# A ring of gathered rows: 24 chunks instead of 16, with the relay of landed and freed slots unrolled

**Profile.** One profiled execution on the slowest core, in us unless ns is written; L12 is line 12 of the kernel. 1 busy time (PEld: TensorE's weight loads), 2 busy tenths in 40 slices (PEclk: granted clock), 3 DMA queues, 4 the chain that ended last, 5 costly groups with the idle time before them and its releaser, 6 DMA issues. The chain is left out here.

```text
span 1126.2 us, 18541 instructions
## 1 busy us (share of the span) xinstructions
PE 930.7 (83%) x3645; PEld 635.0 (56%) x3646; DVE 839.6 (75%) x1756; ACT 543.7 (48%) x953; POOL 611.1 (54%) x526
## 2 busy tenths in 40 slices
PE   2099998369899999999999964699999999999750
PEld 0066665136566566666666652477777777777640
DVE  7988889257666677767667649688888888888736
ACT  0078888123422323333333211277878888888620
POOL 1477777667656556666666100255666555555530
PEclk8599999589999999999999986599999999999985
DMA  8254100366655556555555202389899999998739
GB/s 335 76 146 138 39 29 30 102 179 186 189 153 166 173 152 174 166 172 164 167 171 168 65 10 93 134 318 327 327 332 330 340 322 337 338 335 325 267 120 379
DMA packets 83401, 224.42 MB, mean 199 GB/s; under 512 B 18127, under 2 KB 27215, under 8 KB 82866
## 3 DMA queue, kind: packets, MB, share of 16 engines
q1 hardware_dynamic: 44466, 131.61, 32.5%
q0 software_dynamic: 34304, 84.18, 25.2%
q10 hardware_dynamic: 4608, 8.39, 2.0%
HBM read 202.38 MB, written 38.50 MB: 214 GB/s over the span
## 5 line engine op out<-in xcount | busy, mean ns | idle before, releaser
L433 POOL DMA_INDIRECT raw<-hw_dram,scan x256 | 264.7, 1034 | 160.7 <-SPq L333 80.6
L760 ACT ACTIVATE gw_hi<-raw,scan x158 | 111.6, 721 | 288.3 <-PE psum L600 208.4
L269 PE MATMUL psum<-sw_hi,xt_hi 128*128 128x512 f32 x448 | 187.1, 418 | 2.1 <-DVE acc L1052 2.1
L270 PE MATMUL psum<-sw_hi,xt_lo 128*128 128x512 f32 x448 | 179.5, 401 | 0.0
L271 PE MATMUL psum<-sw_lo,xt_hi 128*128 128x512 f32 x448 | 179.4, 401 | 0.0
L439 POOL DMA_INDIRECT scratch<-xn_dram,rec x62 | 109.0, 1759 | 114.4 <-DVEq L1187 84.1
L603 PE MATMUL psum<-raw,row_w 128*128 x316 | 165.7, 607 | 0.0
L1028 DVE SCALAR_TENSOR_TENSOR gw_lo<-raw,scan,gw_hi x158 | 118.8, 752 | 61.2 <-ACT gw_hi L760 46.2
L414 POOL DMA_INDIRECT sort_dram<-rec,work x112 | 126.4, 1129 | 69.1 <-DVEq L926 35.3
L443 POOL DMA_INDIRECT ys_dram<-scratch,rec x58 | 85.7, 1478 | 118.6 <-ACT scratch L823 104.2
L599 PE MATMUL psum<-gw_hi,row_oh 128*128 x158 | 101.3, 641 | 29.9 <-DVE gw_lo L1028 29.9
(11 more groups left out here) (255 smaller groups left out, 1810.0 us busy)
## 6 DMA issues: line engine op xcount, KB each, us to landing
scan<-in_L_ffn_w_dram SPq DMA_DIRECT2D x96, 512.0 KB, 5.2
work<-in_L_ffn_w_dram SPq DMA_DIRECT2D x96, 512.0 KB, 5.1
ys_dram<-zeros SPq DMA_DIRECT2D x4, 2048.0 KB
acc<-in_x_dram SPq DMA_DIRECT2D x1, 4096.0 KB, 13.8
hw_dram<-scratch ACTq DMA_DIRECT2D x16, 256.0 KB, 3.3
raw<-hw_dram,scan POOLq DMA_INDIRECT x256, 3.7
xn_dram<-scratch ACTq DMA_DIRECT2D x16, 256.0 KB, 3.2
raw<-ys_dram SPq DMA_DIRECT2D x8, 512.0 KB, 7.3
```

The source lines that it names most:

```text
L269: pe.matmul(o, a_hi, b_hi, start=first, stop=False)
L270: pe.matmul(o, a_lo, b_hi, start=False, stop=False)
L433: pool.indirect_dma_start(ring[:, PAIR * j + r], None, hw_dram, bass.IndirectOffsetOnAxis(sdst[:, t:t + 1], 0)).then_inc(gathered[j], 16)
L760: nc.scalar.activation(g_hi[:, bass.ds(((q + b) % 2) * 2 + s, 1), :], ring[:, bass.ds((q % QUADS_RING) * QUAD + 2 * s, 1), :], ACT.Copy, s ...
```

**Old kernel.**

- time, median of 3 runs: 1130.07 us
- time of the profiled execution: 1128.09 us
- its span in the profile: 1126.2 us
- TensorE busy: 930.7 us, 83% of the span
- VectorE busy: 839.6 us, 75%
- GpSimd busy: 611.1 us, 54%
- stage of the aggregation, TensorE: about 211 to 642 us of the span
- TensorE busy from 300 to 310 us, of 10 us: 10.00 us
- TensorE busy from 360 to 400 us, of 40 us: 37.10 us
- TensorE busy from 560 to 600 us, of 40 us: 38.99 us

**Reference program.**

```python
def gnn(H, W, bias, edge_row, edge_col, edge_val):      # H: 2048 x 512, 32768 edges
    HW = H @ W
    msgs = edge_val[:, None] * HW[edge_col]
    out = jax.ops.segment_sum(msgs, edge_row, num_segments=2048)
    return jax.nn.relu(out + bias)

x = x + gnn(layernorm(x), W, bias, src, dst, edge_weight)
x = x + ffn(layernorm(x))      # shared expert, and 2 of 64 experts a row
```

**Change tried.** The ring has 24 slots (six quads) instead of 16. Its first 16 slots are the old place, and the other eight lie over the tile `work`, which the sort uses before the gathers and the experts' weights use afterwards; GpSimd therefore waits once, before it gathers into slot 16, until the sorted table has been turned. The address of a chunk in the ring is now formed from the quad's number modulo 6 instead of modulo 4 in `aggregate`. As 64 quads are no multiple of 6, the relay on SyncE is written out for all quads instead of being a loop over rounds of the ring. The order in the relay, two quads between landing and freeing, is the same.

```diff
--- before.py
+++ after.py
@@ -28,8 +28,9 @@
 QUADS = CHUNKS // QUAD
 PAIR = 2
 PAIRS = CHUNKS // PAIR
-RING = 16
-HALF = RING // 2
+RING = 24
+RAW = 16
+HALF = RAW // 2
 PAIRS_RING = RING // PAIR
 QUADS_RING = RING // QUAD
 FREE_LAG = 2
@@ -91,14 +92,15 @@
 
 
         acc = sb("acc", [P, TILES, D], fp32)
-        raw = sb("raw", [P, 4, KD, D], fp32)
-        ring = raw[:].rearrange("p a k n -> p (a k) n")
+        rows = sb("rows", [P, RING, D], fp32)
+        raw = rows[:, 0:RAW].rearrange("p (a k) n -> p a k n", a=4)
+        work = rows[:, RAW:RING].rearrange("p r n -> p (r n)")
+        ring = rows[:]
         sw_hi = sb("sw_hi", [P, 3, KD, D], f32r)
         sw_lo = sb("sw_lo", [P, 3, KD, D], f32r)
         gw_hi = sb("gw_hi", [P, KD, D], f32r)
         gw_lo = sb("gw_lo", [P, KD, D], f32r)
         scan = sb("scan", [P, TILES * EC], fp32)
-        work = sb("work", [P, TILES * EC], fp32)
         onehot = sb("onehot", [P, TILES * EC], bf16)
         rec = sb("rec", [P, 4, EC], fp32)
         rec_flat = rec[:].rearrange("p f c -> p (f c)")
@@ -138,14 +140,14 @@
         g_hi, g_lo = gw_hi, gw_lo
         ht_hi, ht_lo = gw_hi, gw_lo
 
-        route = ring[:, HALF:RING].rearrange("p r n -> p (r n)")
+        route = ring[:, HALF:RAW].rearrange("p r n -> p (r n)")
         top8 = route[:, 0:128].rearrange("p (t j) -> p t j", t=TILES)
         idx8 = route[:, 128:256].bitcast(u32).rearrange("p (t j) -> p t j", t=TILES)
         r_small = route[:, 256:576].rearrange("p (j k t) -> p j k t", j=10, k=TOPK)
         r_int = route[:, 576:704].bitcast(i32).rearrange("p (j k t) -> p j k t", j=4, k=TOPK)
         x_small = route[:, 1024:1536].rearrange("p (j e) -> p j e", j=8)
         x_int = route[:, 1536:1600].bitcast(i32)
-        stage = sb("stage", [P, RING], u32)
+        stage = sb("stage", [P, 4], u32)
         node_iota = onehot[:].bitcast(fp32)
         node_iota_i = work[:, 1024:2048].bitcast(i32)
         bias_hi = sb("bias_hi", [1, D], f32r)
@@ -187,7 +189,7 @@
 
 
         yg = [t[:, j * TOPK * D:(j + 1) * TOPK * D].rearrange("p (k n) -> p k n", k=TOPK)
-              for t, n in ((ring.rearrange("p r n -> p (r n)"), TILES // 2), (scan, TILES // 4), (work, TILES // 4))
+              for t, n in ((rows[:, 0:RAW].rearrange("p r n -> p (r n)"), TILES // 2), (scan, TILES // 4), (work, TILES // 4))
               for j in range(n)]
 
         sw_part = 3 * KD * D // TILES
@@ -328,20 +330,15 @@
                 sp.sem_inc(landed, 1)
 
             def quad_released(q):
-                used = sp.value_load(quad_free[0:1, bass.ds(q, 1)], min_val=4, max_val=2 * (QUADS + TILES + 1))
+                used = sp.value_load(quad_free[0:1, q:q + 1], min_val=4, max_val=2 * (QUADS + TILES + 1))
                 sp.wait_ge(plain_used, used)
                 sp.sem_inc(freed, 1)
 
-            for j in range(QUADS_RING):
-                pair_landed(0, 2 * j)
-                pair_landed(0, 2 * j + 1)
-                if j >= FREE_LAG:
-                    quad_released(j - FREE_LAG)
-            with sp.Fori(1, QUADS // QUADS_RING) as i:
-                for j in range(QUADS_RING):
-                    pair_landed(i, 2 * j)
-                    pair_landed(i, 2 * j + 1)
-                    quad_released(QUADS_RING * i + (j - FREE_LAG))
+            for q in range(QUADS):
+                for j in range(2):
+                    pair_landed((2 * q + j) // PAIRS_RING, (2 * q + j) % PAIRS_RING)
+                if q >= FREE_LAG:
+                    quad_released(q - FREE_LAG)
             sp.wait_ge(experts_known, 1)
             middle = sp.value_load(groups[0:1, 0:1], min_val=EXPERTS // 2 - 2, max_val=MAX_TILES // 2 - 2)
 
@@ -426,6 +423,8 @@
             pool.wait_ge(dst_ready, 1)
             for p in range(PAIRS):
                 j = p % PAIRS_RING
+                if p == RAW // PAIR:
+                    pool.wait_ge(turned, 3)
                 if p >= PAIRS_RING and p % 2 == 0:
                     pool.wait_ge(freed, p // 2 - QUADS_RING + 1)
                 for r in range(PAIR):
```

**After the run.** Run time went down by 2.5%.

The changed kernel takes 1103.89 us (median of 4 runs, 1094.00 to 1105.69) against 1130.38 us for the kernel before, run beside it: 0.9749 of the time, with a 95% interval of 0.9697 to 0.9800. The profiled execution is the quickest of these runs, 1094.00 us with a span of 1092.2 us.

A forecast was written before the change was run, and what follows sets the result against it. TensorE was taken to set the aggregation's pace except when starved of gathered rows; 4.5 us and 13.6 us of its waits, 18 us in all, could go, about 15 us expected, giving 1115 us, range 1109 to 1126 us.

The forecast's parts named there:

- which chain of waits mattered: Aggregation: GpSimd waits for slots (75.7 us), ScalarE for pairs (42.2), TensorE for splits (16.3 before 300 us, 13.6 after).
- the eight slots would let GpSimd gather on through the shared expert's work: Gathers during TensorE's shared-expert work: eight more slots should remove most of the ring's share of the starving.
- the unrolled relay costs and brings nothing: Relay on SyncE: unrolling it, like the one added wait, costs nothing that ends last.
- modulo 6 was no danger: Register work in 158 half quads: assumed 0.25 us each, 40 us lost, 1155 us; slower by over 0.2% had chance 0.08.
- 13.6 us of recorded waits after 300 us: TensorE's waits for VectorE's split after 300 us of the span: all 13.6 us can go.
- 4.5 us of those before it: TensorE's 16.3 us before 300 us: 7.3 us first-rows wait stays; half of the other 9.0 us, 4.5 us, can go.
- 3 us off again: Aggregation: about 15 us expected of the 18 us that can go, as some bursts will still outrun the gathers.

**Why the prediction was right in its direction and wrong in its size.**

**The main cause.** The time fell from 1130.38 to 1103.89 us because the rows of a walk's fifth quad no longer land late. A regular walk (a tile's pass over its quads of gathered rows, each used in two half quads) needs five quads; a ring of 16 slots holds four, and the fifth can be gathered only once the first has been used. In the tenth tile GpSimd started on it 3.2 us into the walk, and its second pair's split reached TensorE 13.6 us into it; the walk took 15.06 us. With 24 slots it took 13.56 us, and the stage fell from 425.7 to 399.0 us, which is the whole gain. With the ring alone cut back to 16 slots in the changed kernel, the time was 1128.20 us and the stage 425.8 us; with 20 slots, just the five quads, it was 1101.08 us and 399.6 us.

**Right: which chain of waits mattered.** The prediction said that TensorE starves at the end of a chain (GpSimd waits for a slot, ScalarE for a landed pair, VectorE for ScalarE, TensorE for VectorE), that GpSimd has slack on average, and that only TensorE's idle counts. After the change TensorE waits for no split from 300 us on, while GpSimd still waits 42.5 us for slots at no cost. That the eight slots would let GpSimd gather on through the shared expert's work held only in part: in the tenth tile it still stood still, for 4.13 us instead of 6.38 us, until 3.2 us into the walk. But the longer ring held the whole walk's rows by then, and ScalarE's waits for landed pairs fell from 42.2 to 7.5 us.

**Right: the unrolled relay costs and brings nothing.** With the relay put back into a loop and 24 slots kept, the kernel took 1102.55 us, 0.9781 of before (0.9720 to 0.9842), against 1103.89 us with the relay written out.

**Right: modulo 6 was no danger.** Its price would have been paid in each half quad. A walk of eight half quads that had not starved before takes 10.86 us before and after (seventh tile): nothing in a step that waits for nothing.

**Wrong: the recorded idle was taken for the most that could go.** This is the step that failed. The prediction added 13.6 us of recorded waits after 300 us and 4.5 us of those before it, 18 us in all, took 3 us off again and named 1115 us, with 1109 us at best. The walks became 27.0 us shorter. Three terms were off:

- From the fourth tile on the walks became 20.8 us shorter, not 13.6 us. Without a wait, a half quad's first matmul starts before the modelled end of the pair of matmuls ahead of it: after the change the pair that starts at 455.62 us is drawn 1.02 us long, to 456.64 us, and the next matmul begins at 456.42 us. When rows are late this overlap is lost as well, and the profile still draws it as busy. In the tenth tile the last three steps, less 0.21 and 0.83 us of recorded idle, took 1.84, 1.59 and 1.51 us before, and 1.62, 1.08 and 1.77 us after: 0.47 us for two waits that no idle shows, about 0.23 us each, and 5.3 us for the 23 waits. That leaves 1.9 us, 1.7 us of it in one walk: after its longest wait, 2.05 us, TensorE went on at the lower of its two clocks (last section).
- In the first three tiles the longer ring gave back 6.3 us, where half of the recorded 9.0 us, 4.5 us, had been put down. The first tile gained nothing, as expected (19.14 us before, 19.98 us after); the second and the third gave 7.1 us.
- 3 us were taken off for bursts that would still outrun the gathers. None did: from the fourth tile on every walk of ten took 13.54 to 13.58 us with 20 or with 24 slots.

The Trainium skill says of this in "Perfetto Trace Analysis", section "Tensor Engine Instruction (MATMUL, LD_WEIGHTS)", that TensorE's end in a profile is estimated from the size of the instruction and is a model, not a measurement. This case agrees: from 300 to 600 us before the change TensorE is drawn busy for 288.52 of 300 us, 96%, 11.5 us short of all; yet of the 344 us from the end of the third walk to that of the last, 20.8 us were lost, 6%.

**What the trace would have given.** The starts of the matmuls were there before the change. The seventh tile's walk of eight half quads, which didn't starve, gives 10.86 / 8 = 1.36 us a half quad; the 158 half quads of the stage would take 215 us at that pace and took 251.6 us. About 37 us was the starving in all. The first tile, where gathers run back to back already, holds 19.14 - 10.86 = 8.3 us of it, and about 29 us are left for the ring; it gave 27.0 us.

The Trainium skill's "Perfetto Trace Analysis" also says, under "Optimization Strategy", that the same gap repeating on the engine that should be saturated can mean too few buffers. This case agrees: the ninth and tenth half quads were late in each regular walk, and four more slots ended it.

**What stays open.** The profiled execution of the changed kernel was 8 us shorter in what follows the stage than the five other profiles. No run asked why, and no part of the gain rests on it. Nor did any run ask why TensorE's clock falls after one wait of some 2 us and not after another.

**What to carry to other kernels.**

Size a ring by the burst that drains it, not by the mean rates: count the groups that one burst needs, and see which of them can be gathered only after the burst has begun; here it was one in five, and one more group of slots brought all of the gain. To price a wait of TensorE, compare the starts of a step that waited with those of a step that didn't, over the whole stage: here the recorded idle was only a lower bound, 13.6 us where 20.8 us were lost. A loop that relays semaphores on an engine with slack can stay a loop; here it made no difference that could be measured.

**What the runs showed of the hardware that was not expected.**

After a wait of 2.05 us TensorE ran on at the lower of its two clocks, 1.2 GHz. TensorE in the sixth tile before the change (start, duration, line; recorded idle):

```profile
365.35 0.39 PE L600 MATMUL psum<-gw_lo,row_oh 128*128 x1
365.58 1.02 PE L603 MATMUL psum<-raw,row_w 128*128 x2
368.66 0.75 PE L599 MATMUL psum<-gw_hi,row_oh 128*128 x1 [2.05 <-DVE gw_lo L1028]
369.21 0.63 PE L600 MATMUL psum<-gw_lo,row_oh 128*128 x1
369.63 1.91 PE L603 MATMUL psum<-raw,row_w 128*128 x2
371.18 0.79 PE L599 MATMUL psum<-gw_hi,row_oh 128*128 x1
...
372.18 1.02 PE L603 MATMUL psum<-raw,row_w 128*128 x2
```

After 2.05 us of idle the same matmuls take 0.63 and 1.91 us instead of 0.39 and 1.02 us, for one half quad and a bit, and the step that follows the wait took 2.52 us with no idle recorded in it. The granted clock of TensorE over 362 to 374 us, the third figure from the right here (window, length, busy us, clock, DMA share, GB/s), shows it:

```profile
362.00:374.00 12.00, 9.10 (x23) 0.86 0.73 198
```

It doesn't follow each time: with the ring cut back to 16 slots, the same walk had a wait of 1.86 us and the clock stayed at 1.00, and the walk took 20.84 us instead of 21.47 us. With 12 slots, a wait of more than 2 us came in every walk from the second on, but of the thirteen walks from the fourth tile on the clock fell in seven only: it fell in one whose longest wait was 2.05 us and stayed at 1.00 in one with a wait of 2.26 us, so the length of the wait alone doesn't tell. Nor did the fall always cost time there, as four of the walks of ten half quads with it took 19.57 to 19.72 us and those without it 19.58 to 19.84 us: the slower matmuls filled time in which TensorE would have waited for rows. What each wait cost beyond its recorded idle, with the clock at 1.00 too, is the overlap that is lost, about 0.23 us.
